# Unmixed product into transposed banks ahead of group 0, gram last, layer two between cubes, table products for 12 pairs of fields

## What was changed

- The unmixed product is no longer computed as extra columns of each `mix` matmul, copied and added by VectorE. TensorE writes W1-terms times W2 straight into the (transposed) bank of the operand (`v_unmixed`, start), and the mixed part is accumulated onto it by a matmul with the identity (`v_mixed`, stop).
- The whole operand is built before the cubes of group 0; VectorE's sums for it stand ahead of `build_a(0)`.
- In every group the gram product is the last part of `z_group`; layer one begins with x2's half. Layer two's two halves stand between cubes of the next group, layer three later.
- 12 pairs of fields come from table products: 2, 3, 3 and 4 in groups 0 to 3, in place of 2 each. Gathers fall from 88 to 80.

```diff
-L3_AT = 1
-OH_AT = (3, 5)
-WARM_CTX, WARM_T = 9, 14
+L2_AT = ((1, 3), (1, 3), (0, 3))
+L3_AT = 5
+OH_AT = ((7, 11, 11), (3, 5, 11), (3, 5, 11, 11))
+WARM_CTX, WARM_MIX, WARM_T = 20, 4, 12
+V_AHEAD = 3
...
-            dve.memset(R[:, NT // 2:NT, :, :], 0.0).then_inc(zeroed, 1)
+            dve.memset(R[:, :, :, :], 0.0).then_inc(zeroed, 1)
             one_hot()
+            mixed_terms(0)
             split_wt1c()
-            one_hot_rest()
-            build_a(0)
-            pick(0)
-            build_b(0)
-            mixed_terms(0)
-            add_unmixed(0)
             mixed_terms(1)
-            add_unmixed(1)
             own_terms(0)
             own_terms(1)
-            pick(1, 0, 1)
-            build_a(1)
-            pick(1, 1)
-            build_b(1)
-            for g in range(2, G):
-                pick(g)
+            build_a(0)
+            pick(0, 1)
+            build_b(0)
+            one_hot_of(1, 2, 7)
+            for g in range(1, G):
+                if g == 2:
+                    one_hot_of(2, G, 8)
+                pick(g, 0)
                 build_a(g)
+                pick(g, 1)
                 build_b(g)
...
-                        pe.wait_ge(w1_ready, 3)
-                        pe.wait_ge(pre_out, at[("small", 0, 0)] + 1)
+                        keep_warm(WARM_MIX, h1p[:, 0, :])
+                        pe.wait_ge(w1_ready, 1)
                         pe.wait_ge(w2_in, 16)
-                    last = pe.matmul(ps[:, 0:PR + MIX], w2t[:, c, :], w1_of[c // NH], start=True, stop=True)
+                    last = pe.matmul(ps[:, 0:MIX], w2t[:, c, :], w1_of[c // NH], start=True, stop=True)
...
+            def v_unmixed(n):
+                kind, c, m = pre[n]
+                ps = bank_of("pre", n)
+                pe.wait_ge(*bank_free("pre", n))
+                if kind == "v_ac":
+                    for i in range(2):
+                        first, end = (0, HALF) if i == 0 else (HALF, MC)
+                        js = slice((1 - i) * NH + c, (1 - i) * NH + c + m)
+                        pe.matmul(ps[first:end, 0:m * H], w1xc[:, first:end], w2t[:, js, :].rearrange("p j h -> p (j h)"),
+                                  start=True, stop=False)
                 else:
+                    pe.matmul(ps[:, 0:m * H], w1c[:, :], w2t[:, c:c + m, :].rearrange("p j h -> p (j h)"),
+                              start=True, stop=False)
+
+            def v_mixed(n):
+                ...
+                for i in range(m):
+                    last = pe.matmul(ps[0:r, i * H:(i + 1) * H], v[:, c + i, :], ident[:, :], start=False, stop=(i == m - 1))
                 last.then_inc(pre_done, 1)
...
+                pe.wait_ge(t_out, TB * g + NB)
+                if g == 0:
                     pe.wait_ge(pre_out, len(pre))
-                    inner(NH, NF, stop=True).then_inc(z2_done, 1)
-                    return
-                pe.wait_ge(t_out, TB * g + NB)
-                inner(0, NF, start=True)
-                if not tail:
-                    gram_part(g)
-                    pe.wait_ge(t_out, TB * (g + 1))
-                    across(stop=True).then_inc(z2_done, 1)
-                    return
+                inner(start=True)
                 pe.wait_ge(t_out, TB * (g + 1))
                 across(stop=True).then_inc(z2_done, 1)
                 gram_part(g)
+                if not tail:
+                    return
...
                 for n in T_AT:
-                    t_block(g, n, False)
-                    if n + 1 == L3_AT:
+                    t_block(g, n)
+                    done = n + 1 if n < NB else n
+                    look_up(g + 1, picks_after(g, done))
+                    if g > 0 and done in L2_AT[g - 1]:
+                        m = L2_AT[g - 1].index(done)
+                        layer2(g - 1, h2p, m, m + 1)
+                    if g > 0 and done == L3_AT:
                         layer3(g - 1, yp)
...
-                    unmixed, mixed = (0, PR) if c < NH else (MIX, 0)
-                    act.copy(prod[:, c, :], ps[:, unmixed:unmixed + PR])
-                    last = act.copy(mix[:, c, :], ps[:, mixed:mixed + MIX])
+                    last = act.copy(mix[:, c, :], ps[:, 0:MIX])
```

More of the change, by code:

```diff
@@ L47 @@
 LW = 2 * (HALF + NX)
-L3_AT = 1
-OH_AT = (3, 5)
-WARM_CTX, WARM_T = 9, 14
+L2_AT = ((1, 3), (1, 3), (0, 3))
[3 more added lines that the diff above has]
+V_AHEAD = 3
 RING = 4
 MIX = NX + NH * NH
-PR = NIN + NX + NIN + 1
-PR_ACROSS, PR_OWN, PR_ONE = NIN, NIN + NX, PR - 1
 GR = NH * NF + NH * NH
@@ L70 @@
 OH = (3, 5, 8, 10, 13, 17, 18, 22)
-OH_PAIRS = ((0, 13, 17), (0, 18, 22), (1, 3, 5), (1, 13, 17), (2, 3, 5), (2, 8, 10), (3, 3, 5), (3, 8, 10))
+OH_PAIRS = ((0, 13, 17), (0, 18, 22),
[3 rows of a table added]
 NP = len(OH_PAIRS)
@@ L76 @@
 R_ACT = (0, 1)
-OH_FIRST, OH_FIRST_AT = 2, 18
+OH_OF = [sum(pair[0] < g for pair in OH_PAIRS) for g in range(G + 1)]
+OH_FIRST = OH_OF[1]
 T_AT = tuple(range(0, NB, 2)) + tuple(range(NB, TB))
@@ L116, in build @@
         w1 = sb("w1", [P, NF, NF])
-        w2_room = sb("w2_room", [P, NF * PR])
-        prod = w2_room[:, :].rearrange("p (j w) -> p j w", w=PR)
         w2t = sb("w2t", [P, NF, H])
[L122 to L126, removed]
+        w1s = sb("w1s", [P, MIX + NX])
+        w1x = [w1s[:, 0:NX], w1s[:, MIX:MIX + NX]]
+        w1ab = w1s[:, NX:MIX].rearrange("p (u v) -> p u v", v=NH)
+        w1_of = [w1s[:, 0:MIX], w1s[:, NX:MIX + NX]]
+        w1c = sb("w1c", [P, 2 * HALF])
+        w1xc = sb("w1xc", [P, MC])
         w1g = sb("w1g", [P, GR])
@@ L190, in build @@
         vh_mixed = sem("vh_mixed")
-        vh_ready = sem("vh_ready")
+        w1x_copied = sem("w1x_copied")
         zeroed = sem("zeroed")
@@ L236, in build, with picks_after @@
         pre += [("v_ac", j, n) for j, n in cut(NH, 4)]
-        LATE = len(pre)
         pre += [("v_in", j, n) for j, n in cut(NH, 4)]
-        LATER = len(pre)
         pre += [("v_in", NH + j, n) for j, n in cut(NH, 4)]
         at = {b: n for n, b in enumerate(pre)}
-        turns = [("pre", n) for n in range(EARLY)] + [("t", n) for n in range(TB)]
         def picks(g):
[L246 to L250, removed]
+            return [n for n, pair in enumerate(OH_PAIRS) if pair[0] == g]
+        def picks_after(g, n):
+            return [m for i, m in enumerate(picks(g + 1)) if OH_AT[g][i] == n] if g < G - 1 else []
+        turns = [("pre", n) for n in range(len(pre))]
+        for g in range(G):
             for n in range(TB):
[L252 to L255, removed]
+                turns += [("t", TB * g + n)] + [("oh", m) for m in picks_after(g, n)]
             turns += [("z1", g)] + ([("h1", g)] if g < G - 1 else [])
@@ L277, in pick_bank @@
         def pick_bank(g, n):
-            if g > 1:
+            if g > 0:
                 return bank_of("oh", n)[:, :]
-            return [h1p, h2y, h1p, h1p][n][:, :, :].rearrange("p m b -> p (m b)")
+            return [h1p, h2y][n][:, :, :].rearrange("p m b -> p (m b)")
         h1_tail = [bank[:, 0:P] for bank in ring if bank is not bank_of("z1", G - 1)] + [sg[0][:, 0:P]]
@@ L377, in _ @@
             dve.memset(vh_ac[:, :, NX:HALF], 0.0)
+            dve.memset(w1c[:, SGL:ONE], 0.0)
+            dve.memset(w1c[:, ONE + 1:HALF], 0.0)
+            dve.memset(w1c[:, HALF + SGL:2 * HALF], 0.0)
+            dve.memset(w1xc[:, NX:HALF], 0.0)
             dve.memset(t_ac[P // 4:HALF, :, :], 0.0).then_inc(gap_zeroed, 1)
@@ L391, in _ @@
                 dve.wait_ge(ctx_split, 2 * n + 3)
-            dve.memset(R[:, 0:NT // 2, :, :], 0.0)
             dve.wait_ge(w1_in, 16)
@@ L407, in _ @@
                 d0 = o * (NF + 1)
-                pairs_of = w1p[1 - c]
+                pairs_of = w1c[:, c * HALF:c * HALF + NIN]
                 dve.tensor_copy(pairs_of[:, 0:NH], w1flat[:, d0:d0 + (NH - 1) * (NF + 1) + 1:NF + 1])
                 for col, p, q, n in inner_pairs():
[L411 to L417, removed]
+                    last = dve.tensor_tensor(pairs_of[:, col:col + n], w1[:, o + p, o + q:o + q + n],
+                                             w1[:, o + q:o + q + n, o + p], ALU.add)
             last.then_inc(w1_ready, 1)
@@ L463, in mixed_terms @@
                      0, Q1, Q1, Q2).then_inc(vh_mixed, 1)
[L465 to L474, removed]
             def own_terms(c):
@@ L492, in own_terms @@
                 last.then_inc(vh_mixed, 1)
[L494 to L499, removed]
             def to_one_hot(n0, n1, step):
@@ L525, in one_hot, with one_hot_of, pick @@
                 dve.wait_ge(octet_step, 6)
[L527 to L534, removed]
+            def one_hot_of(g, end, step):
+                if g == 1:
+                    dve.wait_ge(octet_rest, 16)
+                to_one_hot(OH_OF[g], OH_OF[end], step)
+            def pick(g, c):
+                for n in [n for n in picks(g) if OH_PAIRS[n][1] // NH == c]:
                     dve.wait_ge(picked, n + 1)
@@ L552, in take_part @@
```

(156 more changed lines are left out.)

## What the kernel has to compute

```
e = stack([tbl_f[ids[:, f]] for f in range(26)], axis=1)        # 512 x 26 x 32
x1 = einsum('bik,bjk,hij->bhk', e, e, W1) + b1[None, :, None]   # 128 maps
x2 = einsum('bik,bjk,hij->bhk', x1, e, W2) + b2[None, :, None]  # 128 maps
z = concatenate([x1, x2], axis=1).sum(-1)                       # 512 x 256
h = concatenate([z, dense_ctx], axis=1)                         # 512 x 272
h = maximum(h @ W_top1 + b_top1, 0)                             # 512
h = maximum(h @ W_top2 + b_top2, 0)                             # 256
y = h @ W_top3
```

## Baseline

| | before |
|---|---|
| median of 3 runs | 152.65 us (152.35 to 153.08) |
| profiled execution, span | 151.2 us |
| PE (TensorE) busy | 129.4 us, 86% |
| DVE (VectorE) busy | 99.8 us, 66% |
| ACT (ScalarE) busy | 74.1 us, 49% |
| POOL (GpSimd) busy | 87.9 us, 58% |
| gathers on GpSimd | 88, 0.99 us each |
| first pair matmul of group 0 | 40.92 us |
| first pair matmul of groups 1 and 2 | 72.22 and 98.13 us |
| granted TensorE clock | 1.00 in all stretches read |

### Profiler output for the unedited kernel

How to read it: one execution, slowest core, us unless ns; L and a number is a source line. 1 busy time by engine, 2 the same in 40 slices (tenths; PEclk the granted TensorE clock), 3 DMA queues, 4 the chain that set the end, 5 groups by cost and what they waited for, 6 DMA issues and landing times.

```text
span 151.2 us, 5226 instructions
## 1 busy us (share of the span) xinstructions
PE 129.4 (86%) x2218; PEld 114.8 (76%) x2218; DVE 99.8 (66%) x338; ACT 74.1 (49%) x201; POOL 87.9 (58%) x96
## 2 busy tenths in 40 slices
PE   5534999983998589998999969999997998599994
PEld 5423566743987579998879969978996997499992
DVE  6889583999999999799179939808993970000000
ACT  1220588486777874619639301374910045490042
POOL 3787777777788777777777777777777000000000
DMA  5986438620013120100114221001431000311000
GB/s 122 386 153 169 114 138 221 179 75 15 17 17 59 52 70 14 18 13 14 17 18 75 53 57 13 13 17 17 88 81 21 4 0 4 54 47 49 0 0 1
DMA packets 9065, 9.36 MB, mean 62 GB/s; under 512 B 3089, under 2 KB 8047, under 8 KB 8862
## 3 DMA queue, kind: packets, MB, share of 16 engines
q1 hardware_dynamic: 5678, 7.55, 17.5%
q0 software_dynamic: 2816, 1.45, 7.1%
q10 hardware_dynamic: 548, 0.04, 0.3%
HBM read 7.99 MB, written 1.04 MB: 60 GB/s over the span
## 4 chain that ended last, share of the span: by engine, by line
PE 46%; DMA 18%; DVE 17%; SPq 10%; ACT 4%; issue 3%; DVEq 0%
PE h2y L760 8%; PE h2y L765 8%; DMA octet<-in_octet_ids 8%; PE ring L716 7%; DMA gram<-gram_scratch 6%; DVE l L583 5%; PE h2y L829 5%; DMA gram_scratch<-t_in 4%; SPq L322 3%; SPq L318 3%; PE ring L744 3%; PE ring L753 3%; PE ring L694 2%; PE ring L717 2%; DVE vh_in L456 2%
## 5 line engine op out<-in xcount | busy, mean ns | idle before, releaser
L358 POOL DMA_INDIRECT emb<-in_tbl,idx x88 | 87.1, 990 | 28.4 <-issue 26.5
L760 PE MATMUL h2y<-t_in,v_in 128*128 128x128 f32 x208 | 24.3, 276 | 0.0
L760 PEld LDWEIGHTS h2y<-t_in,v_in 128*128 128x128 f32 x208 | 23.7, 192 | 0.2
L940 ACT COPY t_in<-ring 128x416 f32<-128x416 f32 x32 | 15.3, 536 | 11.4 <-PE ring L717 11.2
L681 PE MATMUL ring<-w1s,w2t 128*128 128x352 f32 x52 | 17.8, 504 | 3.5 <-DVE w1s L417 3.5
L716 PEld LDWEIGHTS ring<-r,l 64*64 64x64 f32 x512 | 16.5, 134 | 4.6 <-issue 2.2
L716 PE MATMUL ring<-r,l 64*64 64x52 f32 x512 | 18.3, 220 | 1.7 <-issue 1.2
L717 PE MATMUL ring<-r,l 64*64 64x52 f32 x512 | 18.5, 221 | 0.0
L681 PEld LDWEIGHTS ring<-w1s,w2t 128*128 128x128 f32 x52 | 10.9, 211 | 9.7 <-DVE w1s L417 3.6
L717 PEld LDWEIGHTS ring<-r,l 64*64 64x64 f32 x512 | 16.6, 134 | 0.0
L583 DVE TENSOR_TENSOR l<-sg_b,l 128x192 f32<-128x192 f32 (+5 forms) x72 | 16.1, 298 | 0.1
(11 more groups left out here) (142 smaller groups left out, 208.7 us busy)
## 6 DMA issues: line engine op xcount, KB each, us to landing
w2t<-in_L_rec_W SPq DMA_DIRECT2D x1, 1664.0 KB, 7.1
emb<-in_tbl,idx POOLq DMA_INDIRECT x88, 2.9
wt<-in_W_top SPq DMA_DIRECT2D x2, 512.0 KB, 8.9
small_tbl<-in_tbl SPq DMA_DIRECT2D x8, 125.0 KB
octet<-in_octet_ids SPq DMA_DIRECT2D x1, 750.0 KB
gram_scratch<-t_in SPq DMA_DIRECT2D x4, 169.0 KB
gram<-gram_scratch SPq DMA_DIRECT2D x4, 126.0 KB
w<-in_L_rec_W SPq DMA_DIRECT2D x1, 338.0 KB, 7.4
```

Of the source, the lines that this page charges most:

```text
L358: pool.indirect_dma_start(out=emb[:, g, f * K:(f + 1) * K], out_offset=None, in_=a[f"tbl_{f}"][:, :], in_offset=bass.IndirectOffsetOnAxis( ...
L760: last = pe.matmul(z2p, v_in[:, j, :], t_in[:, j, :], start=(start and j == j0), stop=(stop and j == j1 - 1))
L940: act.copy(t_in[:, :, :].rearrange("p j (t q) -> p j t q", q=4)[:, :, t0:t0 + BLK, 2 * h:2 * h + 2], ps[:, 0:BLK * 2 * NF].rearrange("p (t ...
```

## Measured

Change in run time: +1.4%.

The kernel became slower: 155.5 us (median of 4 runs, 154.86 to 155.9) against 152.87 us for the kernel before in the same series (4 runs). The ratio is 1.0145, 95% interval 1.0091 to 1.0200. The forecast was 147.6 us. Some executions of a kernel take over 1.5% longer than its fastest; medians here are of all runs, ratios leave those runs out.

A forecast was written before the change was run, and what follows sets the result against it. VectorE's order of work was taken to bound the kernel before the first pair matmul, TensorE from there on. Group 1 starting 5 us earlier, with later groups cancelling, gave 152.65 - 5 = 147.6 us, range 145.3 to 150.6.

The forecast's parts named there:

- 5 us gained ahead of group 1: Group 1's pair matmuls, at 72.2 us before behind layer two, were to start 5 us earlier.
- Operand's terms on VectorE from about 17 to 30 us, group 0's fields from near 30: Ahead of group 0: about 8.5 us of operand terms remain on VectorE, with the context weights' split among them; fields wait.
- First pair matmul of group 0 near 43.6 us, 2.7 later than before: Start of group 0's cubes: fields beginning near 30 us put it at 43.6, against 40.92 before.
- Behind group 0 the operand's work is gone: After group 0: 13.3 us leave VectorE, and the transposes and their waits leave TensorE.
- Group 1's cubes at 67.2 us: Group 1's start: TensorE's pairs, contraction and layer one give about 66.7 us, VectorE's fields of group 1 about 67.2.
- Layer two between cubes hides perhaps 0.3 us a group: Later groups: placing layer two between cubes was to hide perhaps 0.3 us each time.
- The gram product as the last part saves the 1.26 us wait for the gram matrix: Groups 1 and 2: gram last removes a 1.26 us wait in each, 2.5 us in all.
- Three more look-ups of 1.06 us behind group 1's start cost 3.2 us, cancelled by the gram's 2.5: TensorE in later groups: added look-ups cost 3.2 us, cancelled by gram last and layer two between cubes.
- The way to slower: group 0's fields not before 37 us, and late picks: Late products or copies ahead of group 0, picks delaying each next group by half a microsecond: 154.5 us; slower 0.10.

## Review

### Why the prediction was wrong

The forecast was 147.6 us, from 5 us gained ahead of group 1 and nothing behind it; measured were 155.5 us against 152.87 before.

**The main cause of the slower time** is that three things the change adds lie on TensorE's own path, where the forecast had hidden or omitted them. Each was taken back alone: four more look-ups (with 8 pairs in place of 12 the kernel took 153.2 us, 2.3 less), layer two taken out of a hole and put among the cubes (put back for one group it took 153.1, 2.4 less), and a serial row of operand, copies, warm-up and fills in front of the first cubes (with the fills between the copies and 2 warm-up matmuls for 12 it took 154.1, 1.4 less). Set against the kernel before in the same series of runs, the changed kernel stands at 1.0145 and these three at 0.9959, 1.0063 and 1.0080; the last is not clear of noise by itself. All three edits together: 148.5 us, at 0.9742, 2.6% under the kernel before.

Step by step:

- *Operand's terms on VectorE from about 17 to 30 us, group 0's fields from near 30.* Right: 18.6 to 29.9.
- *First pair matmul of group 0 near 43.6 us, 2.7 later than before.* This is the step that failed first: 48.36, 7.4 later. The forecast let VectorE alone set this start, and VectorE kept to it: the products that the first cubes need were ready near 43.5. But it priced the operand on TensorE at nothing, and the copies and fills of ScalarE behind it too. It takes 15 us there (27.4 to 42.4): each tile now is an accumulating fp32 matmul with the identity, about 0.22 us (0.89 for four), where a transpose was 0.12 (1.60 for 13), and the unmixed part is a further pass. Then come the last copy, 12 warm-up matmuls and, from ScalarE, 5.4 us of fills for group 0, which its program order puts behind the last operand copy. With the fills moved between the copies and the warm-up cut to 2 matmuls the cubes started at 45.1, still 1.5 later than forecast and 0.1 us behind ScalarE's last fill.
- *Behind group 0 the operand's work is gone.* Right in mechanism: from group 0's start to group 1's it took 6.06 us less. But it was not enough against 7.44 us in front: moving the work bought nothing as built.
- *Group 1's cubes at 67.2 us.* Wrong by 6.33 us: 4.76 from the start of group 0, 1.57 from there on. The late start passes on to VectorE, whose look-up for group 1 stands behind four cube pairs of group 0: its products for group 1 ended at 72.2, forecast 67.2, and less those 4.76 us that is 67.4. The forecast saw VectorE's products and TensorE's layer one as the two candidates, and missed the third, ScalarE's row of fills, four activations and fills, which kept TensorE idle for 2.24 us behind layer one. It was there before too, covered by layer two.
- *Layer two between cubes hides perhaps 0.3 us a group.* The sign was wrong at group 1. Put back there, with all else changed, the stage fell from 26.50 to 23.11 us. At groups 2 and 3 no run took it alone.
- *The gram product as the last part saves the 1.26 us wait for the gram matrix.* Right: no such wait is left. No run took it alone.
- *Three more look-ups of 1.06 us behind group 1's start cost 3.2 us, cancelled by the gram's 2.5.* Nearly right in size: with 8 pairs group 1 took 0.8 us less and group 2 1.4, 2.2 of the 3.2, and the total 2.3 us less (that edit also takes one look-up out of group 0). The whole stretch behind group 1's start grew by 1.0 us where it was forecast as even, since layer two and the low clock were added to it.
- *The way to slower: group 0's fields not before 37 us, and late picks.* The time named (154.5) was close by luck: fields began at 29.9, and it was TensorE and ScalarE that were late.

On the clock: between 74 and 78 us the granted clock was 0.62 and 0.52, towards the lower level of 1.2 GHz, right behind 2.24 us without work for TensorE, and with eight identity matmuls in that gap it stayed at 1.00. The filled gap did not shorten the whole (155.7 us). The Trainium skill, page "TensorE: Matmul & The Clock Gate", section "What's actually happening", states that "the default state is throttled, and activity releases the throttle". These two traces agree with it; idle time alone does not settle it here, as the clock stayed at 1.00 behind the 2.40 us gap ahead of group 0.

On the price of tiles: in place, a transposed tile took 0.12 us and an accumulated one 0.22, a factor of 1.8. The same page of the Trainium skill, under "Terms", lists the transpose mode as "4× faster for FP32"; the factor measured here is smaller, and the measurement decides.

What stays open: how much of the 2.6% gain of the three edits is due to the operand's new place and how much to the gram's; what the fall of the clock costs by itself; and what the operand's 15 us on TensorE would leave if built the old way at the new place, which no run tried.

### What to carry to other kernels

Work that stands in a hole behind another engine's chain is almost free; before moving it, ask what the engine will do in the hole. When a stage is moved to the front, price it on every engine it touches, with the in-order copies and fills behind it, and not only on the engine that bounded it at its old place. And taking gathers from an engine with slack by giving matmuls to the busiest one bought nothing here and was paid for there. A row that names one engine as the releaser is worth checking against the ends of the others: here a fill of ScalarE ended 0.1 us before the cubes, and the view named VectorE or nobody.

### What the runs showed of the hardware

An accumulating fp32 matmul of a 128 x 128 tile with the identity shows as two instructions and about 0.22 us a tile, a transpose of the same tile as one and 0.12 us. And a gap of TensorE of about 2 us did not always lower the clock: in the changed kernel it stayed at 1.00 behind the gaps of 2.11 us at 25.3 to 27.4 and of 2.40 at 46.0 to 48.4, and fell behind that of 2.24 at 71.3 to 73.5; with the fills between the copies it fell to 0.50 behind a gap of 1.93 us at 25.0 to 26.9.
